# Three PSUM banks taken in turn over all units of a softmax attention, not anew in each unit

### What is the reference?

```python
qkv = (x @ w_qkv + b_qkv).reshape(b, n, 3, h, hd)
q, k, v = (jnp.transpose(qkv[:, :, m], (0, 2, 1, 3)) for m in range(3))
attn = jnp.einsum('bhqd,bhkd->bhqk', q, k) * hd ** (-0.5)
attn = jax.nn.softmax(attn, axis=-1)
out = jnp.einsum('bhqk,bhkd->bhqd', attn, v)
out = jnp.transpose(out, (0, 2, 1, 3)).reshape(b, n, c)
return out @ w_proj + b_proj
```

### What was edited?

The bank now follows from the number of the step over all units, u * 16 + i modulo 3 (v * 16 + i for the maxima). With this every step waits until the step three before it is read, across the units' ends as well. `read_before` goes. The order of instructions on each engine and everything else stay.

```diff
-        def bank_of(i):
-            return 1 if i == 15 else i % 3
+        def bank_of(u, i):
+            return (u * 16 + i) % 3
...
-        def read_before(i):
-            return {0: -3, 1: 0, 2: -1, 15: 14}.get(i, i - 2)
...
                             if not (now.first and i < 3):
-                                pe.wait_ge(exp_set, u * 16 + read_before(i))
-                            pe.matmul(ps[:, 2 + bank_of(i), :], head_rows(Ks, g, j)[:, t * P:(t + 1) * P],
+                                pe.wait_ge(exp_set, u * 16 + i - 2)
+                            pe.matmul(ps[:, 2 + bank_of(u, i), :], head_rows(Ks, g, j)[:, t * P:(t + 1) * P],
                                       head_rows(Qs, g, j), start=True, stop=True).then_inc(st_mm, 1)
                         if now.max:
                             if not (isinstance(v, int) and v * 16 + i < 3):
-                                pe.wait_ge(max_set, v * 16 + read_before(i))
+                                pe.wait_ge(max_set, v * 16 + i - 2)
                             j2 = max_head(j)
-                            pe.matmul(ps[:, (0, 1, 7)[bank_of(i)], :], head_rows(Qs, g2, j2)[:, t * P:(t + 1) * P],
+                            pe.matmul(ps[:, (0, 1, 7)[bank_of(v, i)], :], head_rows(Qs, g2, j2)[:, t * P:(t + 1) * P],
                                       head_rows(Ks, g2, j2), start=True, stop=True).then_inc(s_mm, 1)
...
-                            act.activation(probs[:, t % 2, j, :], ps[:, 2 + bank_of(i), :], ACT.Exp,
+                            act.activation(probs[:, t % 2, j, :], ps[:, 2 + bank_of(u, i), :], ACT.Exp,
                                            scale=SCALE).then_inc(exp_set, 1)
...
-                            dve.tensor_reduce(nmax[:, g % 2, at:at + 1], ps[:, (0, 1, 7)[bank_of(i)], :], AX, ALU.max,
+                            dve.tensor_reduce(nmax[:, g % 2, at:at + 1], ps[:, (0, 1, 7)[bank_of(v, i)], :], AX, ALU.max,
                                               negate=True).then_inc(max_set, 1)
```

### What did one profiled run look like?

How to read it: one execution, slowest core, us unless ns; L and a number is a source line. 1 busy time by engine, 2 the same in 40 slices (tenths; PEclk the granted TensorE clock), 3 DMA queues, 4 the chain that set the end, 5 groups by cost and what they waited for, 6 DMA issues and landing times.

```text
span 1035.0 us, 17766 instructions
## 1 busy us (share of the span) xinstructions
PE 912.0 (88%) x5384; PEld 590.2 (57%) x5384; DVE 826.5 (80%) x1875; ACT 597.2 (58%) x1234; POOL 550.5 (53%) x606
## 2 busy tenths in 40 slices
PE   5779999999999999989999973989996999999760
PEld 4534343443434343438888863746664888889760
DVE  7677999999999999815555548699996699999775
ACT  6216788888888788863333325413332777767552
POOL 7322488644444444003555545448786288888660
PEclk9999999999999999999999995689998999999995
DMA  6824666453545353025566645014422577776748
GB/s 201 304 79 149 188 191 207 156 157 128 184 117 179 113 177 125 14 92 193 187 204 196 218 132 170 21 48 133 130 63 59 183 209 212 214 217 213 229 131 248
DMA packets 120209, 164.79 MB, mean 159 GB/s; under 512 B 18322, under 2 KB 81907, under 8 KB 117043
## 3 DMA queue, kind: packets, MB, share of 16 engines
q1 hardware_dynamic: 94290, 109.08, 35.6%
q0 software_dynamic: 17376, 50.38, 14.1%
q10 hardware_dynamic: 8448, 4.20, 1.4%
HBM read 103.92 MB, written 60.06 MB: 158 GB/s over the span
## 4 chain that ended last, share of the span: by engine, by line
PE 49%; POOL 21%; DVE 10%; issue 10%; DMA 4%; ACT 3%; SPq 2%; ACTq 0%; POOLq 0%; DVEq 0%
PE ps L1078 11%; PE ps L1179 10%; POOL slots_x L847 8%; POOL token_y L897 8%; PE ps L1226 5%; PE ps L1084 4%; PE ps L366 3%; DVE nmax L1740 3%; PE ps L368 3%; PE ps L367 3%; POOL stage L864 2%; ACT stage L1351 2%; PE ps L1122 2%; POOL everstd L871 2%; DMA stage<-slots_x 1%
## 5 line engine op out<-in xcount | busy, mean ns | idle before, releaser
L1740 DVE TENSOR_REDUCE nmax<-ps 128x1 f32<-128x512 f32 x512 | 324.2, 681 | 37.1 <-PE ps L1084 35.6
L1351 ACT ACTIVATE stage<-ps 128x512 f32<-128x512 f32 x512 | 274.2, 593 | 61.6 <-PE ps L1078 55.4
L897 POOL DMA_INDIRECT token_y<-stage,ids_now x156 | 169.0, 1083 | 109.7 <-DVE stage L1799 52.3
L1084 PE MATMUL ps<-stage,stage 32*128 32x512 f32 x512 | 184.2, 504 | 14.4 <-DVE nmax L1740 13.2
L847 POOL DMA_INDIRECT slots_x<-xn,pos x128 | 153.5, 1199 | 40.8 <-issue 39.6
L1078 PE MATMUL ps<-stage,stage 32*128 32x512 f32 x512 | 167.4, 480 | 8.7 <-ACT stage L1351 6.8
L1078 PEld LDWEIGHTS ps<-stage,stage 32*128 32x128 f32 x512 | 68.2, 181 | 148.6 <-ACT stage L1351 131.6
L1179 PE MATMUL ps<-stage,stage 128*32 128x512 f32 x1024 | 136.4, 605 | 0.0
L1226 PE MATMUL ps<-stage,stage 128*128 128x128 f32 (+1 forms) x1092 | 132.0, 277 | 1.1 <-DVE stage L1869 0.8
L1226 PEld LDWEIGHTS ps<-stage,stage 128*128 128x128 f32 (+1 forms) x1092 | 127.5, 194 | 1.6 <-DVE stage L1869 1.3
L366 PE MATMUL ps<-stage,stage 128*128 128x512 f32 (+1 forms) x322 | 122.1, 379 | 4.2 <-ACT stage L1393 3.1
(11 more groups left out here) (244 smaller groups left out, 1499.1 us busy)
## 6 DMA issues: line engine op xcount, KB each, us to landing
stage<-halves_w SPq DMA_DIRECT2D x23, 1024.0 KB, 5.1
stage<-halves_w SPq DMA_DIRECT2D x23, 704.0 KB, 4.6
stage<-slots_x SPq DMA_DIRECT2D x32, 260.0 KB, 4.2
stage<-q_halves SPq DMA_DIRECT2D x32, 256.0 KB
halves_w<-stage POOLq DMA_DIRECT2D x16, 512.0 KB, 4.3
k_halves<-stage SPq DMA_DIRECT2D x24, 256.0 KB
q_halves<-stage SPq DMA_DIRECT2D x24, 256.0 KB
stage<-k_halves SPq DMA_DIRECT2D x128, 48.0 KB
```

Source lines behind the costliest of these rows:

```text
L897: pool.indirect_dma_start(out=token_y, out_offset=bass.IndirectOffsetOnAxis(ap=ids_now[:, r, q:q + 1], axis=0), in_=ysb[:, r, q, :], in_of ...
L1084: pe.matmul(ps[:, (0, 1, 7)[bank_of(i)], :], head_rows(Qs, g2, j2)[:, t * P:(t + 1) * P], head_rows(Ks, g2, j2), start=True, stop=True).th ...
L1351: act.activation(probs[:, t % 2, j, :], ps[:, 2 + bank_of(i), :], ACT.Exp, scale=SCALE).then_inc(exp_set, 1)
L1740: dve.tensor_reduce(nmax[:, g % 2, at:at + 1], ps[:, (0, 1, 7)[bank_of(i)], :], AX, ALU.max, negate=True).then_inc(max_set, 1)
```

### What were the times without the change?

| | us |
|---|---|
| three timed runs | 1038.88, 1046.06, 1062.87 |
| their median | 1046.06 |
| the profiled execution | 1036.73 |
| its span, first to last instruction | 1035.0 |
| PE busy in the span | 912.0 (88%) |
| DVE busy | 826.5 (80%) |
| ACT busy | 597.2 (58%) |
| POOL busy | 550.5 (53%) |

### What happened to the run time?

The edit saved 1.2% of the run time.

| | before | after |
|---|---|---|
| timed runs, first sitting (6 and 6): median (lowest to highest) | 1038.94 (1036.99 to 1062.87) | 1029.58 (1028.74 to 1029.78) |
| timed runs, second sitting (18 and 12) | 1037.33 (1035.57 to 1060.34) | 1028.81 (1026.04 to 1036.48) |
| profiled execution, time / span, us | 1036.73 / 1035.0 | 1029.66 / 1027.8 |

The ratio of the times is 0.9884 with a 95% interval of 0.9845 to 0.9924 in the first sitting, and 0.9926 (0.9902 to 0.9949) in the second, longer one; both are worked out from the faster executions alone, so they aren't the ratios of the medians in the table. The kernel is faster by about 0.8%, 8.5 us between the medians of the second sitting. The forecast was 8.7 us less and 1037; the 1037 was put on a median of 1046.06 out of three widely scattered runs.

A forecast was written before the change was run, and what follows sets the result against it. VectorE, with least slack, idles 3.3 us of a 47.5 us round. Terms 6 x 0.82 + 7 x 0.24 + 7 x 0.05 + 1.72 = 8.7 us, off the 1046.06 median, gave 1037.4, said as 1037; range 1025 to 1052.

The forecast's parts named there:

- What stood behind the two waits: On TensorE at unit ends: the change is worth the work behind the shortened waits of steps 15 and 1.
- rival B: Whole kernel: another chain of waits takes over and nothing reaches the end, gain 0 to 2 us, 1045; chance 13%.
- No wait is added: TensorE's score matmuls: longer-looking waits of steps 0 and 2 were already implied by its order, so nothing can start later.
- g = 2 to 3: Third to fourth unit of a round, with a projection, 6 times: VectorE gains 0.82 us each, between 0.45 and 0.92.
- Rival A: Boundaries with a projection: the gain follows TensorE's 0.45 us, not VectorE's; 5.5 us in all, 1040.5; chance 15%.
- g = 3 to 0: Fourth unit to the next round's first, 7 times: 0.24 us gained each, between 0.15 and 0.25.
- g = 0 to 1: First to second unit of a round, 7 times: 0.05 us each, all reaching the output projection and VectorE's add.
- g = 1 to 2: Second to third unit of a round: the visible stall only moves by one step, gain 0, at most 0.1 us.
- The lead-in: First two units, with maxima and no exps: 1.12 us and 0.60 us earlier, together 1.72 us.
- about 0.1 before L1341: Sign in the profile: ScalarE's idle time before the projection's high half falls from 1.04 us to about 0.1.
- Rival C: VectorE in the rounds: it runs without gaps, up to 3.3 us a round, 25 us in all, 1021; chance 8%.
- Rival D: TensorE's passes: a new pattern of short stops slows them, 12.8 us per affected round, 1063 to 1133; chance 4%.

The follow-up runs named there:

- old_waits: The kernel after with its new banks, but steps 15 and 1 wait for the reader two steps back, as before: median 1041.98 us, ratio to before 1.0002.
- hold1: The kernel after, but step 1 still waits for step 15 of the unit before, for exps and maxima: median 1035.77 us, ratio to before 0.9966.
- hold15: The kernel after, but step 15 still waits for step 13, for exps and maxima: 1037.76 us, ratio to before 0.9979.
- hold6: The kernel after, but step 6 of the maxima waits for the reader two steps back in every unit: 1056.98 us in a single run.
- extras_early: The kernel after, but each tile's transposes and projections move from its end to right behind its products with V: 1075.55 us, ratio 1.0369.
- max_free: The kernel after, but the exps' steps 15 and 1 wait as before, while the maxima wait as after: 1030.11 us, ratio to before 0.991.

### Why was the prediction right, point by point?

**What stood behind the two waits** was the whole of it, as the prediction put it: with the old waits on new banks the old round returns (old_waits), and rival B (nothing reaches the end) fell with the round of 46.5. "No wait is added" held too: no boundary became longer, no new gap stands in front of r(12) (0.50 us against 0.49), and no unit takes over 0.04 us longer than the same unit before.

**g = 2 to 3.** 0.82 was forecast, with 0.45 and 0.92 as ends. r(0) gained 0.82 to 0.83, mx(15), the projection and the high half 0.91 to 0.92, mx(2) 0.45 (it stands 301.56 - 298.36 = 3.20 behind r(12), and stood about 307.59 - 303.94 = 3.65 behind it). Each size was right, and so was the choice between them: what remains at r(1) is 0.82, and at the next unit's first exp 0.90. Rival A (TensorE's 0.45 stays) would have given a round of about 46.9 and fell. The smaller gain on TensorE is made good as the prediction said, over the next four steps: against r(12), mx(2) is 0.45 earlier, the products and step 3 are 0.35 earlier, and from mx(6) on (3.4 us behind mx(2)) TensorE and VectorE are both 0.80 to 0.83 earlier. What mx(2) lacked was room in front of VectorE's pace and no work of its own.

**g = 3 to 0.** Forecast 0.24; r(0) gained 0.25 against the products, and the first exp 0.18. (The two marks share out the round's 1.07 differently, 0.82 + 0.25 by r(0) and 0.90 + 0.18 by the first exp.) **g = 0 to 1.** Forecast 0.05; the step went from 11.70 to 11.71. This term was wrong, by 0.35 us in the sum: that mx(15) stands 0.05 behind st(15) doesn't say that anything behind it needs it that early. **g = 1 to 2.** Forecast 0, measured 0. The largest idle time that the profile showed in front of a score matmul, 0.67 us, was worth nothing, for the reason given: the products stand behind mx(2), and that waits for r(15). hold1 shows it alone.

**The lead-in.** Forecast 1.12 + 0.60 = 1.72; measured 5.13 - 4.00 = 1.13 in the first unit and 1.80 - 1.13 = 0.67 in the second (0.61 at the V transposes, and 0.06 in the 14 fillers behind them, 5.80 us instead of 5.86). The first exp came only 1.25 earlier, since the first scores began 0.55 later; in the runs here the first maximum starts anywhere from 37.1 to 42.6. In after, hold15 and hold1 the chain of waits has a transfer of the queries' halves (`stage<-q_halves`, 5.33, 9.53 and 8.10 us) just ahead of it.

**The sum.** 8.7 forecast for the attention, 8.34 + 0.55 = 8.9 measured when the later start is set right. The sum came closer than its terms, which is luck in part: against 4.92 + 1.68 + 0.35 for the units, the six boundaries g = 2 to 3 gave 5.4, the seven g = 3 to 0 gave 1.4, g = 0 to 1 nothing, and the last three units, for which nothing was counted, 0.3. Of the 8.9, 7.2 was left at the end of this pair of profiles, and 8.5 between the medians of the longer sitting.

**What the profile should show.** The round (46.4 forecast, 46.48), L366 0.42 behind mx(15), no idle time before r(0), the wait of st(1) moved to st(2): all there. One mark was wrong: "about 0.1 before L1341" was 0.30. I took 0.92 off the idle time of 1.04, but st(15) also came 0.17 earlier (0.99 behind the products instead of 305.19 - 304.03 = 1.16), and with it the exp that ends ScalarE's row before: 1.04 - 0.92 + 0.17 = 0.29.

**Rival C** (25 us, VectorE without gaps) fell: VectorE still idles 46.5 - 43.95 = 2.55 us in a round, part of it in the places that the prediction named (0.50 us before r(12)). **Rival D** (a lower clock) did not come with the change: the round after has 1.00. Stretches at half clock exist (hold1, old_waits, hold6), but in a kernel with all the old waits as well as in others, and in one or two places, not in each round. By the Trainium skill, page "TensorE: Matmul & The Clock Gate", section "A second HAM failure mode: psum-queue depth-cycling", cycling through PSUM banks in each iteration leaves TensorE idle for short times so often that its clock swings between the two levels. The traces don't agree for a round as such: those of before and of after are at 1.00 from the first exp to the last, with three banks in turn and stops of 0.25 to 0.67 us and 0.32 us. Whether such stops have a part in the single stretches at 0.50 stays open.

**The size of the whole** is a different matter. The median before was 1046.06 in the three runs shown and 1037 to 1039 in the 24 of the two sittings (1040.72 and 1038.18 in two more), so 1037 was too high by the 8 us by which that median was. I had seen that the profiled execution pointed to 1028.0 and put the forecast on the median of three instead; with three runs 24 us apart, the profiled execution was the better base. The range's low end was reckoned wrongly too: halfway from 1037 to C's 1021 is 1029 and not 1025 (the 12 taken off is half of C's 25). The measured 1029.58 lies above either, but only just above the right one. The kernel before also scatters more: 7 of its 24 runs lie above 1045, and none of the 18 of after lies above 1036.5. In the two other sittings 6 of 33 runs of before lie above 1045. Whether that is owed to the change stays open. hold1, with the rounds of after, reaches 1045.57, and no trace here shows an execution of before above 1045.

### What carries over to other kernels?

A wait on an in-order queue costs what stands behind it up to the next instruction that would wait for the same event anyway. If that instruction follows directly, the early wait is free (steps 1 and 9: 0 us), however much idle time the profile shows in front of it. If other work lies between, such as the products (step 6: 0.6 us in each unit) or a projection (step 15: 0.9 us in one unit of four), it cost one pitch of the reader or more here. So with n buffers in turn, let the turn run on across loop ends, look first at the steps with other work behind them, and, as far as one variant can say, keep the longest block between two fills shorter than the buffers last (extras_early: 1.6 us and more between two scores, 12% on the round).

### What did the runs show of the hardware that I had not expected?

**Stretches at half clock in mid-attention.** In two profiles (old_waits and hold1) the granted clock is 0.50, the 1.2 GHz level, for 13.7 us, in hold1 from about 199.5 to 213.2, and 1.00 before and after. It cost 5.6 us in each (18.67 and 17.77 us for a unit that steps by 13.08 and 12.18). hold6 has two such stretches, and the profiles of the other ten runs have none between the first exp and the last but for one of 3.4 us near the end in max_free and in extras_early. Before the fall in hold1 TensorE was busy 12.64 of 13.0 us, as in the same stretch one round earlier, where no fall follows; what brings it is not settled here. One such stretch is two thirds of what the change brings, so single runs of this kernel can't decide about it and the unit steps of a profile can. In the stretch, eight products take

```profile
209.14 1.94 PE L1178 MATMUL ps<-stage,stage 128*32 128x512 f32 x8
```

against 1.06 elsewhere.

**The lead-in runs at half clock.** The prediction took passes of 0.43 us against 0.23 as a price for other stops of TensorE. The clock record of before begins only at about 82 us, and its table of windows prints 1.00 for all that lies ahead, where nothing is recorded. The record of after begins at 23 us and shows the slow passes to be the lower level; the window of after at 60 to 79 us (from 82 to 101 it has 1.00):

```profile
60.00:79.00 19.00, 14.64 (x32) 7.39 (x33) 11.14 (x29) 2.11 (x6) 8.36 (x7) 0.50 0.36 108
```

So the price that I gave rival D was that of the lower level, not of the stops. The level rises at 80.6 us, among the 14 filler matmuls ahead of the first exp. When it rises is worth a microsecond: in after these fillers take 5.80 us, and in the same kernel's other profile (after_again), where it rises at 78 (the fillers come every 0.43 us until then and every 0.23 behind),

```profile
75.19 4.83 PE L1163 MATMUL ps<-xT_hi,wq_hi 128*128 128x512 f32 x14 [0.69 <-ACT stage L1378]
```

they take 4.83. A kernel that makes it rise earlier wasn't tried.
